# One opening block: modulation, first norm, latent projection and the splits of the first head's inputs

## The chip, the cores and the metric

The kernel runs on one core of one Trainium2 chip. The metric is the device time of one execution in microseconds (us). TensorE (PE, its weight loads PEld), VectorE (DVE), ScalarE (ACT), GpSimd (POOL) and the DMA queues fed by SyncE (SPq) each run their own instruction stream; they meet through semaphores.

## What is computed

Two layers over 1024 tokens of width 256, each an attention and a mixture of experts, all with adaptive normalisation. The part that matters here is the head of layer 0:

```python
mod = (_silu(L0_c) @ L0_wmod).reshape(L0_c.shape[0], 6, 1, -1)
sa, ca, ga, sb, cb, gb = (mod[:, 0], mod[:, 1], mod[:, 2], mod[:, 3], mod[:, 4], mod[:, 5])
ga = (2 * (ga >= 0) - 1) * jnp.maximum(jnp.abs(ga), 0.25)
gb = (2 * (gb >= 0) - 1) * jnp.maximum(jnp.abs(gb), 0.25)
h = _layernorm(x, axis=-1) * (1 + ca) + sa
x = x + ga * _L0_attn_ref(h, ...)
...
# _L0_attn_ref: 16 heads of 128
q = (x @ wq).reshape(B, T, H, Dh)
c_kv = x @ w_down                      # the latent, 128 wide
kv_up = (c_kv @ w_up).reshape(B, T, H, 2 * Dh)
q, k = _apply_rope(q, 0), _apply_rope(k, 0)
# causal softmax attention, then @ wo
```

What follows (the second norm, the experts of layer 0, layer 1) starts from x after this attention.

## The kernel before

The program is a sequence of blocks. At the end of a block all engines meet at a barrier, and the next block's instructions start behind it.

1. `modulation` (L60): SyncE loads `c_col`, the whole `wmod` (1.5 MB), the whole `x_res` (1 MB), constants, then `wo`, `wv_t`, `mask_w` and the rope table. ScalarE makes `s_col` = silu(c). VectorE copies each column of it to a 128x128 tile `s_wide`, so that PE's product with `wmod` gives the modulation row repeated on all 128 partitions: three banks of 512 columns, 12 PE instructions (a float32 product is two instructions). VectorE takes the statistics of the eight token tiles (`tile_stats`, L128), copies the three banks to `modv`, and `finish_modulation` (L48) makes 1 + scale and the gates out of it in five instructions.
2. `norm_turned` (L192): PE turns the scale and shift rows to columns (L225), ScalarE takes the square root of the variances, VectorE normalises tile by tile (L250), PE turns each tile (L233), ScalarE and VectorE each fold scale and shift into one half of the features on the way out of PSUM (L218, L240) to `hT` (its buffer is named `tok_T` in the trace).
3. `latent` (L261): `ckvT` = w_down.T @ hT in float32, 8 PE instructions on 512 columns, and `ckv`, the same turned.
4. `attention0` (L294): a front part and then, from the first line of L440, the steps of 16 heads in a fixed order (`steps`, L355). The front part splits `hT`, `ckvT` and the first head's weights into a high and a low fp32r part, multiplies `wv_t` and `wo` head by head into `wo` (L484 on PE, the copies L591 on ScalarE), and makes the first head's q and k in four units of 512 columns (`project`, L413): PE writes a unit into `pj_ps`, VectorE multiplies it with the rope table (`rope_first`, `rope_second`: L496, L497, L500), GpSimd adds (L600), ScalarE rounds to the high part (L544), GpSimd subtracts for the low part (L610). All units use the single bank `pj_ps`, so PE starts unit n when VectorE has read unit n-1. The first step of a head waits for units 0 and 1 (`qk_split` 2) and, for the first head, for all eight copies of L591.
5. `output0` (L651) is the block after the last head.

## Time and profile before

| | us |
|---|---|
| median of 3 runs | 882.89 (882.44 to 886.66) |
| the profiled execution, own time | 884.58 |
| its span | 882.6 |
| first attention step on PE (L440) | 61.2 from the span's start |
| output0 starts | 435.8 |

The rows of the section below are of two kinds. A windows row gives a stretch and the busy time of each engine in it with the granted clock of TensorE (1.00 is 2.4 GHz, 0.50 is 1.2 GHz) and the DMA rate. A timeline row gives start, duration, engine, line, operation, output and inputs, and in brackets how long the engine had been idle and what released it; "x3" is three merged instructions.

### The profile page before, as it was taken

The numbers are of one execution on the slowest core, as the hardware profiler recorded it, in microseconds if no ns is written. First come the engines' busy times: TensorE is split into PE (matmuls) and PEld (weight loads), VectorE is DVE, ScalarE is ACT, GpSimd is POOL, SyncE is SP. The second block draws the span as 40 slices with busy tenths as digits, with TensorE's granted clock in tenths as the row PEclk, the third lists the DMA queues.
The fourth block names the chain that finished last, engine by engine and source line by source line (L and its number), as shares of the span: only waits on it lengthen the run. The fifth ranks groups of instructions, "written<-read, shape, count | busy, mean of one in ns | idle before, by whom it ended". The sixth has DMA issues, their size and how long they took to land. (4 is left out here: it accounts for less than half of the span.)

```text
span 882.6 us, 15620 instructions
## 1 busy us (share of the span) xinstructions
PE 773.4 (88%) x5202; PEld 658.6 (75%) x5216; DVE 557.2 (63%) x1300; ACT 376.6 (43%) x805; POOL 371.5 (42%) x369
## 2 busy tenths in 40 slices
PE   4869999999999999999989838993597976999996
PEld 1448899888998989999889625663286855888885
DVE  4457777777777777776378477757545843545444
ACT  1346566665666656666633222221433232222221
POOL 0157777777777777776200022112201303534431
PEclk9779999999999999999999869997597985999998
DMA  8000000000000000000110527971101001121101
GB/s 333 18 10 10 10 10 9 9 9 9 9 9 9 9 9 9 1 1 1 34 58 25 191 85 226 263 229 47 46 1 65 1 2 36 42 62 42 48 21 48
DMA packets 23289, 45.35 MB, mean 51 GB/s; under 512 B 4304, under 2 KB 15952, under 8 KB 22608
## 3 DMA queue, kind: packets, MB, share of 16 engines
q1 hardware_dynamic: 22480, 42.71, 15.2%
q0 software_dynamic: 768, 2.10, 0.9%
q8 instruction: 25, 0.41, 0.2%
q14 instruction: 16, 0.13, 0.0%
HBM read 42.70 MB, written 2.10 MB: 51 GB/s over the span
## 5 line engine op out<-in xcount | busy, mean ns | idle before, releaser
L463 PE MATMUL o_ps<-wv_t,ckv 128*128 128x128 f32 x1152 | 152.1, 277 | 4.7 <-DVE outT L527 4.7
L463 PEld LDWEIGHTS o_ps<-wv_t,ckv 128*128 128x128 f32 x1152 | 138.5, 192 | 10.9 <-issue 10.5
L619 POOL TENSOR_SCALAR wide<-wide,rinv 128x128 f32<-128x128 f32 (+7 forms) x128 | 96.1, 750 | 102.6 <-DVE rinv L512 102.6
L578 ACT ACTIVATE wide<-s_ps,nmax 128x128 f32<-128x128 f32 (+7 forms) x128 | 95.0, 742 | 50.1 <-DVE nmax L519 48.6
L519 DVE CUSTOM_DVE_ANT_0 s_ps<-s_ps,mask_w 128x128 f32<-128x128 f32 (+7 forms) x128 | 96.8, 756 | 12.3 <-PE s_ps L440 9.4
L610 POOL TENSOR_TENSOR qk_lo<-ckvT,qk_hi 128x512 fp32r<-128x512 f32 x64 | 82.2, 1285 | 9.1 <-ACT qk_hi L544 9.1
L453 PE MATMUL t_ps<-ident,wide 128*128 128x128 f32 x576 | 83.8, 272 | 1.6 <-POOL wide L619 1.4
L600 POOL TENSOR_TENSOR ckvT<-tok_T 128x512 f32<-128x512 f32 x64 | 82.6, 1291 | 3.0 <-DVE tok_T L500 3.0
L565 ACT ACTIVATE wv_t<-t_ps 128x512 f32<-128x512 f32 (+3 forms) x128 | 66.0, 515 | 40.8 <-PE t_ps L453 40.1
L440 PE MATMUL s_ps<-qk_hi 128*128 128x256 f32 (+2 forms) x192 | 76.3, 397 | 3.0 <-ACT wo L591 3.0
L453 PEld LDWEIGHTS t_ps<-ident,wide 128*128 128x128 f32 x576 | 69.2, 140 | 12.2 <-POOL wide L619 2.8
L527 DVE COPY outT<-o_ps 128x128 f32 (+1 forms) x128 | 37.1, 290 | 46.8 <-PE o_ps L463 46.1
L440 PE MATMUL s_ps<-qk_hi,qk_lo 128*128 128x256 f32 (+2 forms) x192 | 65.9, 343 | 0.0
L440 PE MATMUL s_ps<-qk_lo,qk_hi 128*128 128x256 f32 (+2 forms) x192 | 65.6, 342 | 0.0
L544 ACT ACTIVATE qk_hi<-ckvT 128x512 fp32r<-128x512 f32 x64 | 40.4, 632 | 56.0 <-POOL ckvT L600 56.0
L496 DVE TENSOR_TENSOR tok_T<-pj_ps,table 128x512 f32<-128x512 f32 x64 | 44.0, 687 | 18.1 <-POOL ckvT L600 9.2
L1693 DVE TENSOR_TENSOR e_glu<-e_sil,up_ps 128x512 f32<-128x512 f32 x28 | 19.2, 687 | 56.8 <-PE up_ps L1629 56.8
L1135 POOL DMA_INDIRECT e_slots_x<-h_rows,e_number x16 | 16.4, 1022 | 72.9 <-DVE e_number L1094 72.6
L1629 PE MATMUL up_ps<-h_hi,wu_hi 128*128 128x512 f32 x112 | 44.7, 400 | 1.7 <-PEq L1438 1.7
L500 DVE TENSOR_TENSOR tok_T<-pj_ps,table 64x512 f32<-64x512 f32 x64 | 43.8, 684 | 1.9
L497 DVE TENSOR_TENSOR tok_T<-pj_ps,table 64x512 f32<-64x512 f32 x64 | 44.3, 692 | 0.9
L1629 PE MATMUL up_ps<-h_hi,wu_lo 128*128 128x512 f32 x112 | 44.4, 397 | 0.0
(284 smaller groups left out, 1864.9 us busy)
## 6 DMA issues: line engine op xcount, KB each, us to landing
e_up<-in_w_up SPq DMA_DIRECT2D x16, 768.0 KB, 5.3
e_dn<-in_w_dn SPq DMA_DIRECT2D x16, 384.0 KB, 6.4
wu<-in_w_up SPq DMA_DIRECT2D x14, 320.0 KB, 3.0
wo<-in_wo_p SPq DMA_DIRECT2D x1, 2048.0 KB, 10.3
w_qk<-in_wq_split SPq DMA_DIRECT2D x16, 128.0 KB, 2.2
wd<-in_w_dn SPq DMA_DIRECT2D x14, 128.0 KB, 2.1
wmod<-in_L_wmod SPq DMA_DIRECT2D x1, 1536.0 KB, 6.3
wide<-in_wmod_p SPq DMA_DIRECT2D x1, 1536.0 KB, 6.1
```

The source lines that it names most:

```text
L440: mm = pe.matmul(s_ps[i % 2][:, bank, 0:top - lo], q[u][:, 0, i * P:(i + 1) * P], k[u][:, 1, lo:top], start=(m == 0), stop=(m == 2), skip_ ...
L453: mm = pe.transpose(t_ps[j][:, (kb % 4) * P:(kb % 4 + 1) * P], probs[tp % 4][:, kb * P:(kb + 1) * P], ident[:])
L463: mm = pe.matmul(o_ps[:, 0:P], ckv[:, kb, :], probsT[tv % 2][:, kb, :], start=(kb == 0), stop=(kb == tv))
L496: dve.tensor_tensor(rope_a[j % 2], pj_ps[:], rope[:, 0, half(j)], ALU.mult)
L497: dve.tensor_tensor(rope_b[j % 2][0:P // 2], pj_ps[P // 2:P, :], rope[P // 2:P, 1, half(j)], ALU.mult)
L519: dve.tensor_tensor_reduce(view, view, mask, -DH ** -0.5, 3e38, ALU.add, ALU.min, nmax[:, i % 4:i % 4 + 1]).then_inc(max_done, 1)
L565: act.activation(probsT[tp % 2][:, 0:w, :], t_ps[0][:, 0:w * P].rearrange("p (a c) -> p a c", a=w), ACT.Copy).then_inc(t_copied[0], 1)
L578: act.activation(out, view, ACT.Exp, bias=nmax[:, i % 4:i % 4 + 1], scale=-1.0, accum_out=rowsum[:, i % 4:i % 4 + 1]).then_inc(exp_done, 1)
L600: pool.tensor_tensor(rope_r[j % 2], rope_a[j % 2], rope_b[j % 2], ALU.add).then_inc(rope_done, 1)
L610: pool.tensor_tensor(qk_lo[u][:, j % 2, half(j)], rope_r[j % 2], qk_hi[u][:, j % 2, half(j)], ALU.subtract).then_inc(qk_split, 1)
L619: pool.tensor_scalar(p, p, rinv[:, t1 % 4:t1 % 4 + 1], 1.0, ALU.mult, ALU.mult).then_inc(norm_done, 1)
L1629: mm = pe.matmul(out[:], w[b][:, cols], h[:, k, toks], start=(k == 0 and n == 0), stop=(k == KD - 1 and n == 2))
```

## The change

Blocks 1 to 3 become one block, `opening`, and parts of the front of `attention0` move into it.

- Loads: `wmod` comes in two parts (columns 0 to 511 first, the other 1024 after the first head's weights), `x_res` in two halves of four tiles. `wmod` and the normalised tiles `h` lie in parts of `outT`, which is free at that time. The first head's `w_qk` is loaded here. The rope table comes ahead of `wo` and `wv_t`.
- Columns: scale and shift for the first norm come as columns directly, from eight products (16 instructions) of a 128x128 piece of `wmod` with one column of `s_col`. The row products of bank 0 follow behind them, those of banks 1 and 2 stand after each half's latent. `finish_modulation` moves to the start of VectorE's part of `output0`.
- Tokens in two halves: statistics, square root and reciprocal for four tiles; GpSimd normalises them (before: VectorE); PE turns them into one bank per feature half and token half; the folds are then one instruction of 512 columns on ScalarE and one on VectorE.
- Splits: the high part of `hT` on ScalarE, the low part half on GpSimd and half on VectorE, `w_down` split too, and the latent from fp32r products (six per token half at 512 columns).
- Front of `attention0`: the four units of the first head go to four different banks (`pj_ps`, `o_ps`, `t_ps[0]`, `t_ps[1]`), all ahead of the L484 products, and the high parts of q and k stand at places 0, 1, 2 and 4 between the eight copies into `wo` (before: 4 to 7).

```diff
+                sp.dma_start(wmod[:, :, 0:512], wmod_d[:, :, 0:512]).then_inc(w0_loaded, 16)
+                sp.dma_start(x_res[:, 0:4, :], x_d[:, 0:4, :]).then_inc(x_loaded[0], 16)
...
+                act.wait_ge(const_loaded, 32)
+                for b in range(2):
+                    act.wait_ge(norm_sems.mv, 4 * b + 4)
+                    act.activation(std[:, 4 * b:4 * b + 4], mv[:, 4 * b:4 * b + 4, 1], ACT.Sqrt, bias=eps_col[:]).then_inc(std_done, 1)
...
+                    act.activation(tok.hT_hi[:, :, half(b)], tok_T[:, :, half(b)], ACT.Copy).then_inc(hi_done, 1)
...
+                        for k in range(KD):
+                            mm = pe.matmul(col_ps[:, KD * j + i:KD * j + i + 1], wmod[:, k, (KD * j + i) * P:(KD * j + i + 1) * P], s_col[:, 0, k:k + 1],
+                                           start=(k == 0), stop=(k == KD - 1))
+                mm.then_inc(cols_ready, 1)
+                pe.wait_ge(wide_done, KD)
+                rows(0)
...
+                pe.wait_ge(down_lo_done, 1)
+                latent(0)
+                turn_latent(0)
+                pe.wait_ge(w1_loaded, 16)
+                pe.wait_ge(cols_done, 2)
+                rows(1)
+                latent(1)
+                turn_latent(1)
+                pe.wait_ge(mod_copied, 1)
+                rows(2)
...
+                    pool.wait_ge(rstd_done, 2 * b + 2)
+                    for t in range(4 * b, 4 * b + 4):
+                        pool.tensor_scalar(h[:, t, :], x_res[:, t, :], neg_mean[:, t:t + 1], rstd[:, t:t + 1], ALU.add, ALU.mult).then_inc(norm_sems.h, 1)
+                pool.wait_ge(down_hi_done, 1)
+                pool.tensor_tensor(down_lo[:], w_down[:], down_hi[:], ALU.subtract).then_inc(down_lo_done, 1)
+                for b in range(2):
+                    pool.wait_ge(hi_done, b + 1)
+                    pool.tensor_tensor(tok.hT_lo[:, 0, half(b)], tok_T[:, 0, half(b)], tok.hT_hi[:, 0, half(b)], ALU.subtract).then_inc(lo0_done, 1)
...
+                    out = (pj_ps, o_ps, t_ps[0], t_ps[1])[j] if first else pj_ps
...
-                    if n >= 4:
-                        high_qk(0, n - 4, n - 4)
+                    if n in (0, 1, 2, 4):
+                        j = min(n, 3)
+                        high_qk(0, j, j)
...
+                finish_modulation(dve, modv[0][:].rearrange("p (a b d) -> p a b d", a=2, b=3), gneg, gsign, gate_step)
+                dve.wait_ge(gate_step, 5)
                 dve.wait_ge(hi_done, 1)
                 dve.tensor_tensor(wo_lo[:], wo[:], wo_hi[:], ALU.subtract).then_inc(lo_done, 1)
```

Three places show the new order. First VectorE at the start. Before, from the last tile's statistics to the columns (`mod_ps` are the row banks, `gneg` and `gsign` belong to the gates):

```order
L132 BN_AGGR mv<-stats 128x2 [waits ln_stats]
L114 COPY modv0<-mod_ps0 128x512 [waits mod_ready]
L114 COPY modv0<-mod_ps1 128x512 [waits mod_ready]
L114 COPY modv0<-mod_ps2 128x512 [waits mod_ready]
L51 TENSOR_SCALAR modv0<-modv0 128x2x256 [waits mod_copied]
L52 TENSOR_SCALAR gneg<-modv0 128x512
L53 TENSOR_SCALAR gsign<-modv0 128x512
L55 TENSOR_TENSOR gneg<-gneg,modv0 128x512 [waits gate_step]
L57 SCALAR_TENSOR_TENSOR modv0<-gsign,gneg 128x2x256 [waits gate_step]
L74 UNCONDITIONAL_BRANCH
L236 UNCONDITIONAL_BRANCH [waits barrier_Pool_Activation_PE_DVE_SP_release]
L244 COPY ln0_cols<-ln0_col_ps 128x4 [waits ln_cols]
```

And now, from the columns to the first half's reciprocal:

```order
L215 COPY op_cols<-op_col_ps 128x2 [waits op_cols_ready]
L216 TENSOR_SCALAR op_cols<-op_col_ps 128x2
L268 BN_STATS stats<-x_res 128x6 [waits op_x_loaded0]
L270 BN_AGGR mv<-stats 128x2 [waits ln_stats]
L268 BN_STATS stats<-x_res 128x6
L270 BN_AGGR mv<-stats 128x2 [waits ln_stats]
L268 BN_STATS stats<-x_res 128x6
L270 BN_AGGR mv<-stats 128x2 [waits ln_stats]
L268 BN_STATS stats<-x_res 128x6
L270 BN_AGGR mv<-stats 128x2 [waits ln_stats]
L222 TENSOR_SCALAR op_neg<-mv 128x4 [waits ln_mv]
L224 RECIPROCAL op_rstd<-op_std 128x4 [waits op_std_done]
```

The columns now stand ahead of the statistics, and the copies and the gates are gone from here. Second, PE at the start of `attention0`. Before:

```order
L484 MATMUL s_ps0<-wo,wv_t 128x256 [waits late_loaded]
L484 MATMUL s_ps0<-wo,wv_t 128x256 x3
L484 MATMUL s_ps1<-wo,wv_t 128x256 x2
L422 MATMUL pj_ps<-hT_hi,w_hi0 128x512 [waits a0_w_split,a0_x_lo]
L423 MATMUL pj_ps<-hT_hi,w_lo0 128x512
L424 MATMUL pj_ps<-hT_lo,w_hi0 128x512
L422 MATMUL pj_ps<-hT_hi,w_hi0 128x512
L423 MATMUL pj_ps<-hT_hi,w_lo0 128x512
L424 MATMUL pj_ps<-hT_lo,w_hi0 128x512
```

And now:

```order
L526 MATMUL pj_ps<-hT_hi,w_hi0 128x512 [waits a0_w_split]
L527 MATMUL pj_ps<-hT_hi,w_lo0 128x512
L528 MATMUL pj_ps<-hT_lo,w_hi0 128x512
L526 MATMUL pj_ps<-hT_hi,w_hi0 128x512
L527 MATMUL pj_ps<-hT_hi,w_lo0 128x512
L528 MATMUL pj_ps<-hT_lo,w_hi0 128x512
L526 MATMUL o_ps<-ckvT_hi,w_hi0 128x512
L527 MATMUL o_ps<-ckvT_hi,w_lo0 128x512
L528 MATMUL o_ps<-ckvT_lo,w_hi0 128x512
L526 MATMUL t_ps0<-hT_hi,w_hi0 128x512
L527 MATMUL t_ps0<-hT_hi,w_lo0 128x512
L528 MATMUL t_ps0<-hT_lo,w_hi0 128x512
```

The units stand first and in a row, with no wait between them. Third, ScalarE in the same place. Before (`x_hi` work first, then four copies, then units and copies in turn):

```order
L581 ACTIVATE hT_hi<-tok_T 128x2x512
L550 ACTIVATE w_hi0<-w_qk 128x384 [waits a0_w_ready]
L583 ACTIVATE ckvT_hi<-ckvT 128x512
L584 ACTIVATE hT_hi<-tok_T 128x2x512
L585 ACTIVATE ckvT_hi<-ckvT 128x512
L550 ACTIVATE w_hi1<-w_qk 128x384 [waits a0_w_ready]
L591 ACTIVATE wo<-s_ps0 128x512 [waits a0_wov_ready] x2
L591 ACTIVATE wo<-s_ps1 128x512 [waits a0_wov_ready] x2
L544 ACTIVATE qk_hi0<-ckvT 128x512 [waits a0_rope_done]
L591 ACTIVATE wo<-s_ps0 128x512 [waits a0_wov_ready]
```

And now:

```order
L640 ACTIVATE w_hi1<-w_qk 128x384 [waits a0_w_ready]
L634 ACTIVATE qk_hi0<-ckvT 128x512 [waits a0_rope_done]
L677 ACTIVATE wo<-s_ps0 128x512 [waits a0_wov_ready]
L634 ACTIVATE qk_hi0<-ckvT 128x512 [waits a0_rope_done]
L677 ACTIVATE wo<-s_ps0 128x512 [waits a0_wov_ready]
L634 ACTIVATE qk_hi0<-ckvT 128x512 [waits a0_rope_done]
L677 ACTIVATE wo<-s_ps1 128x512 [waits a0_wov_ready] x2
L634 ACTIVATE qk_hi0<-ckvT 128x512 [waits a0_rope_done]
L677 ACTIVATE wo<-s_ps0 128x512 [waits a0_wov_ready] x2
L677 ACTIVATE wo<-s_ps1 128x512 [waits a0_wov_ready] x2
L668 ACT_TABLE_LOAD
```

Four copies now stand behind the last high part, before it was one.

## Rows read from the trace of the kernel before

**Rows 1.** Windows: stretch; PE, PEld, DVE, ACT, POOL busy; PEclk; DMA share; GB/s

```profile
8.14:14.00 5.86, 5.86 (x7) 2.52 (x8) 2.54 (x11) 0.00 (x0) 0.00 (x0) 1.00 1.12 400
...
20.30:28.30 8.00, 5.56 (x20) 2.81 (x20) 5.89 (x18) 5.10 (x10) 0.00 (x0) 0.53 0.20 83
28.55:34.50 5.95, 5.92 (x7) 2.52 (x8) 0.69 (x1) 0.00 (x0) 0.00 (x0) 0.50 0.00 0
...
61.93:65.40 3.47, 3.47 (x11) 2.89 (x11) 1.48 (x6) 1.94 (x6) 0.46 (x2) 0.52 0.02 5
...
85.00:107.00 22.00, 21.70 (x154) 19.86 (x153) 16.50 (x41) 14.03 (x31) 15.60 (x16) 1.00 0.04 10
```

**Rows 2.** Timeline of modulation and of the norm's start

```profile
8.14 8.33 PE L101 MATMUL mod_ps<-wmod,s_wide 128*128 128x512 f32 x12 [8.14 <-DMA wmod<-in_L_wmod]
...
11.29 0.43 DVE L130 BATCH_NORM_STATS2 stats<-x_res 128x6 f32<-128x256 f32 x1 [7.30 <-DMA x_res<-in_L_attn_x]
...
15.54 1.85 DVE L114 COPY modv<-mod_ps 128x512 f32<-128x512 f32 x3
17.43 0.43 DVE L51 TENSOR_SCALAR modv<-modv 128x512 f32<-128x512 f32 x1
...
19.29 0.69 DVE L57 SCALAR_TENSOR_TENSOR modv<-gsign,gneg 128x512 f32<-128x512 f32 x1
20.26 1.28 ACT L213 ACT_TABLE_LOAD   x1 [16.66 <-PEq L74]
...
20.30 0.63 PE L225 MATMUL ln_col_ps<-ident,modv 128*128 128x128 f32 x4 [3.83 <-PEq L74]
...
21.89 0.20 DVE L246 RECIPROCAL ln_rstd<-ln_std 128x8 f32<-128x8 f32 x1 [0.76 <-ACT ln_std L213]
```

**Rows 3.** Timeline of the latent's end

```profile
35.23 0.69 DVE L285 COPY ckvT<-lat_ps 128x512 f32<-128x512 f32 x1 [2.17 <-PE lat_ps L273]
...
35.98 0.66 PE L278 MATMUL lat_ps<-ident,ckvT 128*128 128x128 f32 x4 [0.35 <-DVE ckvT L285]
```

**Rows 4.** Timeline of the front of attention0: splits, first projection, rope, copies, first step

```profile
37.56 1.06 ACT L581 ACTIVATE hT_hi<-tok_T 128x1024 fp32r<-128x1024 f32 x1 [0.29 <-PEq L267]
...
41.77 0.47 PE L422 MATMUL pj_ps<-hT_hi,w_hi 128*128 128x512 f32 x1 [1.37 <-POOL w_lo L605]
...
43.01 0.40 PE L424 MATMUL pj_ps<-hT_lo,w_hi 128*128 128x512 f32 x1
...
44.77 2.04 ACT L591 ACTIVATE wo<-s_ps 128x512 f32<-128x512 f32 x4
44.94 0.99 POOL L605 TENSOR_TENSOR w_lo<-w_qk,w_hi 128x384 fp32r<-128x384 f32 x1 [0.47 <-ACT w_hi L550]
...
46.34 0.68 DVE L500 TENSOR_TENSOR tok_T<-pj_ps,table 64x512 f32<-64x512 f32 x1
...
47.10 1.29 POOL L600 TENSOR_TENSOR ckvT<-tok_T 128x512 f32<-128x512 f32 x1 [1.17 <-DVE tok_T L500]
...
50.36 1.27 POOL L600 TENSOR_TENSOR ckvT<-tok_T 128x512 f32<-128x512 f32 x1
...
60.02 0.63 ACT L544 ACTIVATE qk_hi<-ckvT 128x512 fp32r<-128x512 f32 x1 [2.04 <-POOL ckvT L600]
...
61.19 0.39 PE L440 MATMUL s_ps<-qk_hi 128*128 128x256 f32 x1 [2.97 <-ACT wo L591]
```

**Rows 5.** Timeline, a VectorE subtraction beside one of GpSimd

```profile
42.09 2.38 POOL L631 TENSOR_TENSOR hT_lo<-tok_T,hT_hi 128x1024 fp32r<-128x1024 f32 x1 [0.47 <-ACT hT_hi L584]
...
42.57 2.45 DVE L532 TENSOR_TENSOR ckvT_lo<-ckvT,ckvT_hi 128x512 fp32r<-128x512 f32 x1 [0.40 <-ACT ckvT_hi L585]
```

**Rows 6.** Timeline of an attention step: PE's float32 products, GpSimd on 256 columns

```profile
89.06 1.86 PEld L463 LDWEIGHTS o_ps<-wv_t,ckv 128*128 128x128 f32 x16 [0.23 <-issue]
...
90.06 0.48 POOL L619 TENSOR_SCALAR wide<-wide,rinv 128x256 f32<-128x256 f32 x1 [2.02 <-DVE rinv L512]
```

**Rows 7.** Timeline of output0's start on VectorE

```profile
439.48 4.42 DVE L751 TENSOR_TENSOR wo_lo<-wo,wo_hi 128x4096 fp32r<-128x4096 f32 x1 [3.95 <-ACT wo_hi L690]
```

More of the change, by code:

```diff
@@ L95, in _, with rows, latent @@
             @block.tensor
             def _(pe):
-                pe.wait_ge(wmod_loaded, 16)
+                def rows(n):
+                    for k in range(KD):
+                        mm = pe.matmul((col_ps if n == 1 else mod_ps)[:], s_wide[:, k, :], wmod[:, k, n * 512:(n + 1) * 512],
+                                       start=(k == 0), stop=(k == KD - 1))
+                    mm.then_inc(mod_ready, 1)
+                def latent(b):
+                    pe.wait_ge(lo0_done, b + 1)
+                    pe.wait_ge(lo1_done, b + 1)
+                    for k in range(KD):
+                        for n, (w, x) in enumerate(((down_hi, tok.hT_hi), (down_lo, tok.hT_hi), (down_hi, tok.hT_lo))):
+                            mm = pe.matmul(lat_ps[b][:], w[:, k, :], x[:, k, half(b)], start=(k == 0 and n == 0), stop=(k == KD - 1 and n == 2))
+                    mm.then_inc(lat_ready, 1)
@@ L119 @@
+    norm_sems.norms += 1
+    norm_sems.tiled += 1
+    return sems
 class NormSems:
@@ L648, in __init__, with output0 @@
         self.ones_b, self.before_b = sb("ones_b", [P, P], BF16), sb("before_b", [P, P], BF16)
-def output0(nc, src, done_sems, norm_sems, stats, mv, outT, wo, gate, x_res, scale, shift, routing, ident, eps_col):
+def output0(nc, src, done_sems, norm_sems, stats, mv, modv, outT, wo, gate, x_res, scale, shift, routing, ident, eps_col):
     with ExitStack() as ctx:
```

249 lines of the change are left out of this document (141 added, 108 removed).

## The prediction, on record before the changed kernel was timed

> **What bounds the kernel now.** I read the windows first, to see which engine fills which stretch, then the timeline of the first 62 us, then single rows for prices. From the first attention step on, PE is the bound: 21.70 of 22 us in a steady stretch [rows 1]. Nothing in the change touches that part, so what counts is when it starts: 61.19 us [rows 4]. Ahead of it no engine is full. The opening is a chain of hand-overs through four blocks: wmod lands at 8.14, x_res at 11.29, statistics to 15.54, copies and gates on VectorE to 19.98 (19.29 + 0.69), a table load and the square root to 22.09 (21.89 + 0.20) [rows 2], turns and folds to 28.3, then the latent, whose PE part runs at the low clock (0.50) for 5.95 us [rows 1], up to the start of attention0's work at 37.56 [rows 4]. The second piece, 37.56 to 61.19, is 23.6 us: splits, four units through one bank, eight copies [rows 4]. I work out both pieces anew; the difference is the gain.
>
> **The opening after the change.** All times from the span's start; each step takes its duration from the nearest row.
> 1. First part of wmod: 1 MB less lies ahead of it than before, at the 400 GB/s of [rows 1] 2.6 us, so 8.14 - 2.6 = 5.5. The first half of x_res has 1.5 MB less ahead: 11.29 - 3.9 = 7.4, not late.
> 2. Sixteen one-column products. No row shows one. Low end: the four turns at the low clock took 0.63, 0.16 each [rows 2], so 2.5 us; high end: sixteen float32 products on 128 columns took about 2.0 us at full clock [rows 6], twice that at the low clock, 4.0. PE after idling runs low: the first wmod products came every 0.85 us (seven in 5.86, while the record says 1.00), the later ones every 0.43 [rows 1, 2]. I take 3.2, the middle: columns at 8.7, and 9.1 after VectorE's two small reads.
> 3. Statistics of four tiles: eight took 15.54 - 11.29 = 4.25 [rows 2], so 2.1: 11.2. The order shows that ScalarE's table load waits for them too, so table load, square root and reciprocal follow in full, 22.09 - 20.26 = 1.8 [rows 2]: 13.0.
> 4. Second half: VectorE 2.1 more for statistics, then 0.7 for negation, square root and reciprocal (the table is loaded): 15.8. GpSimd's normalising, four tiles at 0.48 [rows 6]: 17.7. Does it slow the statistics beside it? No row has that pair. The bounds are 0 and the 1.9 us of GpSimd's own time; I take 0, since VectorE's reads of 512 columns kept their 0.68 to 0.69 beside GpSimd in the front of attention0 [rows 4], and keep 1.9 for the range.
> 5. Folds of the first half (0.7) and its high part (1.06 [rows 4]) on ScalarE end near 17.8, beside that. GpSimd then has w_down's low part, about 0.7 (0.99 for 384 columns [rows 4]), and its half of the low part, 1.28 as the 512-column operations of [rows 4]: 19.7. VectorE takes the other half at the same moment. In [rows 5] such a VectorE subtraction took 2.45 instead of about 0.6, ending 0.55 after GpSimd's: the two take turns. That adds 0 to 0.6; I take 0.5: 20.2.
> 6. Now PE is the chain. Latent of half 0, six fp32r products: 0.25 each at full clock ((43.01 - 41.77)/5 [rows 4]), 0.43 at the low one, where I expect PE, since it did little from 12 to 20: 2.6, to 22.8. Copy 0.8 and turns 0.65 [rows 3]: 24.2. Row products of bank 1, four at 0.85, going over to 0.43 when PE has been busy for about as long as in [rows 2]: 2.9, to 27.1. Latent of half 1 at full clock 1.5, copy 0.8, turns 0.6: 30.0. Bank 2: 1.8. ScalarE's copy 0.6 and the barrier 0.3: 32.7.
> So attention0 starts at 32.7 instead of 37.56: **4.9 us earlier**. Its moved work (first weights, splits) is in there. Of the opening's own loads, the rest of wmod ends near 13 and the last, wv_t, near 24 at 400 GB/s: hidden, by 8 us.
>
> The Trainium skill (SBUF — State Buffer, "Who interferes with whom") says that VectorE and GpSimd hold one port pair by turns, and that a VectorE instruction with two SBUF inputs contends with a GpSimd one that reads SBUF while one with at most one input outside the fast modes does not. By it step 4 costs 0 and not up to 1.9, and the shared low part in step 5 saves nothing against one engine doing both. [Rows 5] agree on the second; no row here shows the first.
>
> **The front of attention0 after the change**, from its start S. PE's first unit: six products, 1.6 with its latency. VectorE's three reads, 3 x 0.69: S + 3.8. From there GpSimd is the chain: from one addition to the next is 50.36 - 47.10 = 3.26 us [rows 4] (addition, rounding on ScalarE, subtraction). The bank is no longer waited for. Unit 1's subtraction ends at S + 10.3, the second head's weights take 1.0, units 2 and 3 are added by S + 15.8 (11.3 + 3.26 + 1.27). The last rounding, 0.65: S + 16.5. Behind it stand four copies, before one: four took 2.04 [rows 4]. S + 18.6 against 23.6 before: **5.0 us**. What is late next is ScalarE with those copies; GpSimd's last subtraction ends at S + 17.8 and is hidden. If the copies went ahead of the last unit, another 1.5 us would come free.
>
> **Output0.** The five gate instructions, 19.98 - 17.43 = 2.55 us [rows 2], now stand ahead of wo_lo, where VectorE was idle 3.95 us waiting for ScalarE [rows 7]: hidden, with 1.4 to spare. Without that cover they would cost 2.55.
>
> **Sum.** 4.9 + 5.0 = 9.9 us. The profiled execution took 884.6 and would take 874.7; the median 882.9 becomes **873.0**. The heads, output0 and all that follows shift as they are.
>
> **Rivals.**
> A. PE stays at the low clock through the whole opening. For it: the clock was at 0.53 in the 8 us of turns although PE counts 5.56 us busy there, and at 0.50 in the 5.95 of the latent [rows 1]; the new chain has gaps for a copy after each latent. Price: bank 1's last two products (0.8), latent 1 (1.1), turns and bank 2 (1.9), and the first unit of attention0 (1.1): 4.9. The gain is then 5.0, the time 877.9.
> B. The opening is shorter than I think: products of one column at the low end (0.7), the wmod part earlier (0.5), PE at the full clock from the first latent (1.1 + 1.2). Against it: PE idles before that latent. Gain 13.4: 869.5.
> C. The change of order does not pay in the opening: GpSimd and VectorE block each other in step 4 as well (1.9) and A holds too. Gain 3.1: 879.8, within what a measurement can tell from no change.
> D. Slower. TensorE's clock in the later stages falls at other places. After the waits at the first step it was low for 3.47 us (61.93 to 65.40 at 0.52) [rows 1], which costs half of that, 1.7. If the earlier start put the later short stages out of step, so that nine more such falls came than before, 15 us would be lost: 888. It decides from six falls on, which eat the gain. Against it: those stages keep their order and durations, and the steady heads have no wait long enough.
>
> **How the numbers follow.** My sum, 871 to 876 with the spread of the unknown prices: 0.52. A 0.20, B 0.14, C and its like 0.09, D 0.05. The range takes in the first three nearly whole: 868.5 to 878.5 leaves out D, C and the tails. A measurement of this kernel can tell about 0.5%, 4.4 us, from no change, so the bound lies at 878.5: faster 0.86, same 0.09, slower 0.05.
>
> **What would show it.** In the changed profile the column products' first and last start (step 2: 5.5 and 8.5); the start of the first latent near 20 (steps 3 to 5); 0.43 a product in the first latent and about 0.25 in the second (step 6, or A); the second table load directly behind the fourth tile's statistics; attention0's first product at 32.7; first step on PE near 51.3 with four copies right ahead of it; wo_lo in output0 starting right behind wo_hi. Wrong would be: statistics of the second half slower than 0.53 a tile (C), a first step before 48 or after 56, or a steady head that takes another time than before (D).

## The result and the profile after

The changed kernel takes **879.68 us** (median; 879.27 to 881.18), the kernel before 883.36 (882.15 to 887.87): a ratio of 0.9947 with an interval of 0.9931 to 0.9964. In a second measurement it was 877.59 against 883.38, ratio 0.9933 (0.9913 to 0.9952). The change gains 0.5 to 0.7%, 3.7 to 5.8 us. I had forecast 873.0 with a range of 868.5 to 878.5, a gain of 9.9: the direction held, the size did not. The first median lies outside the range, the second just inside it.

The profiled execution of the changed kernel took 879.65 (span 877.7). TensorE's rows of its opening, from the timeline (start, duration, engine, line, operation, and in brackets the idle time and what ended it), answer to [rows 2] and [rows 3]:

```profile
6.38 3.54 PE L187 MATMUL op_col_ps<-s_col,outT 128*128 128x1 f32 x16 [6.38 <-DMA outT<-in_L_wmod]
9.78 3.34 PE L164 MATMUL op_mod_ps<-outT,s_wide 128*128 128x512 f32 x4
15.02 2.21 PE L196 MATMUL op_turn<-ident,outT 128*128 128x128 f32 x8 [1.89 <-POOL outT L242]
17.57 2.30 PE L196 MATMUL op_turn<-ident,outT 128*128 128x128 f32 x8 [0.34 <-POOL outT L242]
21.60 0.77 PE L173 MATMUL op_lat<-hT_hi,down_hi 128*128 128x512 f32 x1 [1.73 <-POOL hT_lo L247]
22.16 0.63 PE L173 MATMUL op_lat<-hT_hi,down_lo 128*128 128x512 f32 x1
22.59 0.63 PE L173 MATMUL op_lat<-hT_lo,down_hi 128*128 128x512 f32 x1
...
25.28 1.11 PE L179 MATMUL op_turn<-ident,ckvT 128*128 128x128 f32 x4 [0.79 <-DVE ckvT L233]
26.19 3.60 PE L164 MATMUL op_col_ps<-outT,s_wide 128*128 128x512 f32 x4
28.82 1.20 PE L173 MATMUL op_lat<-hT_hi,down_hi 128*128 128x512 f32 x1
29.86 0.39 PE L173 MATMUL op_lat<-hT_hi,down_lo 128*128 128x512 f32 x1
30.09 0.39 PE L173 MATMUL op_lat<-hT_lo,down_hi 128*128 128x512 f32 x1
...
32.47 1.88 PE L164 MATMUL op_mod_ps<-outT,s_wide 128*128 128x512 f32 x4
35.30 0.47 PE L526 MATMUL pj_ps<-hT_hi,w_hi 128*128 128x512 f32 x1 [0.94 <-PEq L108]
```

Read the starts, since the ends of matmuls are modelled. The first latent's products follow each other at 0.43 us (22.16 to 22.59), the second's at 0.23 (29.86 to 30.09). Between them stand bank 1's rows, 3.60 us for four, where the same four take 1.88 at 32.47. So TensorE's clock rose from the low level (1.2 GHz) to the full one only behind bank 1's rows. The windows' granted clock says the same (0.50 is the low level, 1.00 the full one; the columns are stretch; length, PE, PEld, DVE, ACT, POOL busy; granted clock, DMA share, GB/s):

```profile
21.60:27.00 5.40, 4.61 (x11) 3.04 (x12) 2.12 (x3) 1.84 (x3) 2.56 (x2) 0.50 0.24 93
28.82:35.30 6.48, 4.75 (x17) 2.34 (x15) 1.38 (x2) 2.31 (x4) 0.00 (x0) 0.94 0.00 0
```

VectorE, ScalarE and GpSimd in the same opening, from the timeline:

```profile
10.10 0.42 DVE L268 BATCH_NORM_STATS2 stats<-x_res 128x6 f32<-128x256 f32 x1
...
12.40 1.28 ACT L136 ACT_TABLE_LOAD   x1 [8.80 <-DVE mv L270]
13.70 0.30 ACT L136 ACTIVATE op_std<-mv,eps_col 128x4 f32<-128x4 f32 x1
...
14.12 0.40 DVE L268 BATCH_NORM_STATS2 stats<-x_res 128x6 f32<-128x256 f32 x1
14.32 2.17 POOL L242 TENSOR_SCALAR outT<-x_res,op_neg,op_rstd 128x256 f32<-128x256 f32 x4 [13.86 <-DVE op_rstd L224]
...
14.65 0.39 DVE L268 BATCH_NORM_STATS2 stats<-x_res 128x6 f32<-128x256 f32 x1
...
19.34 1.03 DVE L230 TENSOR_TENSOR hT_lo<-tok_T,hT_hi 128x512 fp32r<-128x512 f32 x1 [1.19 <-ACT hT_hi L145]
...
19.78 1.72 POOL L247 TENSOR_TENSOR hT_lo<-tok_T,hT_hi 128x512 fp32r<-128x512 f32 x1
```

The front's end, which answers to [rows 4]: four copies into `wo`, and the first attention step behind them.

```profile
51.71 2.04 ACT L677 ACTIVATE wo<-s_ps 128x512 f32<-128x512 f32 x4
...
53.81 0.58 PE L544 MATMUL s_ps<-qk_hi 128*128 128x256 f32 x1 [1.86 <-ACT wo L677]
```

And `output0` on VectorE, answering to [rows 7]: the gates end, and `wo_lo` still waits 1.15 us for ScalarE.

```profile
430.67 0.69 DVE L57 SCALAR_TENSOR_TENSOR modv<-gsign,gneg 128x512 f32<-128x512 f32 x1
432.51 4.43 DVE L839 TENSOR_TENSOR wo_lo<-wo,wo_hi 128x4096 fp32r<-128x4096 f32 x1 [1.15 <-ACT wo_hi L776]
```

To see where a lead is lost, the table takes marks out of the timeline: attention0's first product (S), the first step, the start of `output0`, of the routing block (first load of `e_sel`), the first reload of `e_up`, the start of layer 1 and the first store to `out`. Times in us from the span's start; the last two columns are stages worked out from them.

| profile | S | first step | output0 | routing | reload | layer 1 | out | front | routing to reload |
|---|---|---|---|---|---|---|---|---|---|
| before | 37.58 | 61.19 | 435.80 | 493.69 | 532.98 | 611.91 | 876.70 | 23.61 | 39.29 |
| after | 35.30 | 53.81 | 428.76 | 486.75 | 529.04 | 607.34 | 871.87 | 18.51 | 42.29 |
| lead of after | 2.28 | 7.38 | 7.04 | 6.94 | 3.94 | 4.57 | 4.83 | 5.10 | -3.00 |

The lead is 7.4 at the first step, stands at 6.9 after the sixteen heads and `output0`, and drops by 3.0 inside the routing block, whose code the change does not touch. The windows of exactly that stage and of the one behind it (stretch; length, then PE, PEld, DVE, ACT, POOL busy with counts; granted clock, DMA share, GB/s), before:

```profile
493.69:532.98 39.29, 24.46 (x206) 15.54 (x208) 25.69 (x70) 9.80 (x25) 7.27 (x7) 0.70 0.48 152
532.98:611.91 78.93, 67.25 (x717) 48.34 (x728) 53.09 (x124) 18.50 (x66) 15.33 (x15) 0.95 0.66 199
```

and after:

```profile
486.75:529.04 42.29, 27.79 (x206) 17.36 (x208) 26.16 (x70) 9.83 (x25) 7.27 (x7) 0.62 0.45 141
529.04:607.34 78.30, 67.45 (x717) 47.94 (x728) 52.69 (x123) 18.50 (x65) 15.35 (x15) 0.94 0.66 201
```

The same 206 matmuls are busy for 3.3 us more, VectorE, ScalarE and GpSimd for nearly the same, and the granted clock is 0.62 instead of 0.70. The work is the same; TensorE's clock was not. This is one profile of each kernel; the last experiment shows how much of the 3.0 belongs to the kernels.

### The profile page after: what moved, and what is told of

Read it like the earlier page. It is cut to its first block and busy times, and to the rows that moved or that the text cites. A ratio compares the mean times of both kernels' runs of the same rounds, so it can differ in the third digit from the quotient of the medians.

```text
span 877.7 us, 15625 instructions
## 1 busy us (share of the span) xinstructions
PE 775.1 (88%) x5218; PEld 662.1 (75%) x5232; DVE 550.7 (63%) x1288; ACT 376.7 (43%) x804; POOL 377.5 (43%) x379
## 5 line engine op out<-in xcount | busy, mean ns | idle before, releaser
L686 POOL TENSOR_TENSOR ckvT<-tok_T 128x512 f32<-128x512 f32 x64 | 82.7, 1292 | 15.1 <-DVE tok_T L596 15.1
L557 PEld LDWEIGHTS t_ps<-ident,wide 128*128 128x128 f32 x576 | 69.1, 140 | 12.3 <-POOL wide L705 2.9
L592 DVE TENSOR_TENSOR tok_T<-pj_ps,table 128x512 f32<-128x512 f32 x61 | 41.9, 687 | 16.0 <-POOL ckvT L686 9.0
L1223 POOL DMA_INDIRECT e_slots_x<-h_rows,e_number x16 | 16.4, 1024 | 74.4 <-DVE e_number L1182 74.1
L1717 PE MATMUL up_ps<-h_lo,wu_hi 128*128 128x512 f32 x112 | 44.3, 395 | 0.0
L596 DVE TENSOR_TENSOR tok_T<-pj_ps,table 64x512 f32<-64x512 f32 x61 | 41.7, 684 | 1.8
```

The costliest lines, as they stand in the source:

```text
L557: mm = pe.transpose(t_ps[j][:, (kb % 4) * P:(kb % 4 + 1) * P], probs[tp % 4][:, kb * P:(kb + 1) * P], ident[:])
L592: dve.tensor_tensor(rope_a[j % 2], x[:], rope[:, 0, half(j)], ALU.mult)
L686: pool.tensor_tensor(rope_r[j % 2], rope_a[j % 2], rope_b[j % 2], ALU.add).then_inc(rope_done, 1)
L1717: mm = pe.matmul(out[:], w[b][:, cols], h[:, k, toks], start=(k == 0 and n == 0), stop=(k == KD - 1 and n == 2))
```

## The experiments

Theory 1: the missing gain behind the first step is lost to TensorE's clock in routing. Theory 2, its rival: something in the changed kernel (a buffer, a DMA, a different order) makes the stage itself longer. Theory 3, for the opening: bank 1's rows and the latents are late since PE comes to them at the low clock.

**Idle TensorE time filled, in both kernels.** The same extra products, on data that is at hand, go into a bank whose contents are not used. The first two calls of `fill` are 256-column float32 products in the routing block, behind the position products and behind the turns; the others are 512-column bf16 products ahead of the first steps of the experts.

```diff
+                fill(4)
                 pe.wait_ge(place_done, 1)
...
+                fill(5)
...
+                    if b < 0:
+                        fill(6 if b == -AHEAD else 3)
...
+                    if b == -1:
+                        fill(9)
```

> The kernel before, with extra products on TensorE (into a bank nobody reads) in the idle stretches of the routing block and of the first steps of the experts of layer 0: nine float32 products of 256 columns and 24 bf16 products of 512. Clock theory (of the 7.4 us that the changed kernel leads by at the first attention step, some 3 are lost between the start of the routing block and the first expert weights because TensorE stands longer at the low clock there): with TensorE kept busy the stretch from the first load of the routing block to the first reload of expert weights (39.3 us before, 42.3 in the changed kernel) takes the same time in both kernels, within 0.5 us, and no more than 38 to 40. Rival (something of the changed kernel itself, its buffers or semaphores, makes that stretch longer): it stays about 3 us longer in the changed kernel with the extra products too.

> The changed kernel with the same extra products. Clock theory: the stretch from the routing block's first load to the first reload of expert weights is within 0.5 us of that of the kernel before with the same products, and the two differ in total time by 6 to 7.4 us, where without them it is 3.7. Rival: the stretch stays 3 us longer and the totals differ by 3.7 to 5.

On one chip, where the kernel before took 885.95 (883.63 to 888.59), the kernel before with the fill took 882.1 (880.66 to 883.52), ratio 0.9953 (0.9929 to 0.9976), and the changed one with the fill 874.21 (873.49 to 875.99), ratio 0.9865 (0.9839 to 0.9891). The stage in the profile of the first:

```profile
493.89:532.15 38.26, 31.86 (x244) 20.25 (x247) 25.73 (x70) 9.80 (x25) 7.26 (x7) 0.87 0.53 156
```

and of the second:

```profile
487.64:525.98 38.34, 31.85 (x244) 20.48 (x247) 25.72 (x70) 9.80 (x25) 7.25 (x7) 0.87 0.52 156
```

By the code 39 matmul instructions are added (18 float32, and 21 bf16 where the expectation says 24); the trace shows 38 of them. With them the stage is shorter than without, and equal in both kernels to 0.1 us. Theory 2 falls: with the clock held up, nothing in the changed kernel makes the stage longer. Between the two filled kernels the change gains 882.1 - 874.2 = 7.9 us, more than the 6 to 7.4 expected; in their profiles 6.92 stand at the first step (61.28 against 54.36). That is more than the 3.7 to 5.8 without the fill, but the intervals barely part, so how much of the total the clock behind the first step takes from this change is not settled by these runs.

**The first step delayed on purpose.** ScalarE makes four (delay2) or eight (delay4) copies of 512 columns more, ahead of the last four copies into `wo`; everything behind comes later by that and is otherwise the changed kernel. The diff is delay2's; delay4 has `range(8)`.

```diff
+                    if n == 4:
+                        for i in range(4):
+                            act.activation(outT[:, 12 + i // 2, i % 2 * 512:i % 2 * 512 + 512], ckvT_hi[:, 0:512], ACT.Copy)
```

> The changed kernel with four more copies of 512 columns on ScalarE ahead of the first attention step (their output is overwritten later). They move the first step from 53.8 to 55.9. If a lead passes through unchanged, the total grows by 2.0. Clock theory: the time from output0 on depends on where its start falls, so the total grows by something else, anywhere between -1 and +5, with the routing stretch away from 42.3 and TensorE's mean granted clock there changed.

> As the last one with eight copies: first step at 57.9, 4.1 later. A lead that passes through unchanged gives +4.1. Clock theory: again something else, and the two delays together are not on one line through zero.

delay2: 880.39 (878.28 to 881.87), ratio 0.9923 (0.9895 to 0.9951) against the same 885.95. delay4: 884.27 (880.81 to 887.17), ratio 0.9983 (0.9964 to 1.0001). The fronts are 20.58 and 22.66 us long, 2.1 more for each four copies, so ScalarE's copies are the front's end. A lead passed on unchanged would have cost 2.1 and 4.2 us in the totals. Against the changed kernel's ratios (0.9947 and 0.9933), delay4 costs 3.2 to 4.4 us; delay2 shows no cost, though its interval leaves room for 2. So the totals do not tell a lead that passes through from one that does not. The routing stage stayed at 42.46 and 42.28, although delay4 reaches it at 489.59, 4 us ahead of the first profile of the kernel before. Giving the lead away did not restore 39.3 in these two profiles. A surprise came in `output0`: it took 56.46 and 56.47 instead of 57.99, which gives back 1.5 of the delay. Why is not settled.

**The front with one bank and the old order.** The splits stay in the opening block; the units go back to `pj_ps` alone, between the products for `wo`, and the high parts to places 4 to 7.

```diff
-                    out = (pj_ps, o_ps, t_ps[0], t_ps[1])[j] if first else pj_ps
-                    if not first:
-                        pe.wait_ge(ab_done, n)
+                    out = pj_ps
+                    wait_pos(pe, ab_done, n)
...
-                for j in range(4):
-                    project(0, 0, j, j)
...
+                    if 3 <= n < 7:
+                        project(0, 0, n - 3, n - 3)
...
-                    if n in (0, 1, 2, 4):
-                        j = min(n, 3)
-                        high_qk(0, j, j)
+                    if n >= 4:
+                        high_qk(0, n - 4, n - 4)
```

> The changed kernel's opening block with the front of attention0 in the old manner: the first head's units through the one bank pj_ps, at the places 3 to 6 between the products of wv_t and wo, and the high parts at places 4 to 7 on ScalarE. It prices the two halves of the change apart. By the sum (front worth 5.0 us, GpSimd the chain in the new one): the front takes about 22 us instead of 18.5 and the first step stands near 57.5; the old 23.6 held also the splits that the opening has taken over, some 4 us up to the first projection, so part of the 5.0 belongs to that move. Rival (the four banks are worth nothing, the whole 5 us came from the moved splits): 18.5 to 19.5.

874.61 against 883.46 in one execution each. This and the next three runs have one execution per kernel, and executions of the kernel before lay between 879.46 and 888.59, so their totals prove little; read their stages. The front is 19.65 us from its first product (33.02) to the first step (52.67): four banks and the new order are worth 19.65 - 18.51 = **1.1 us**, and the rest of the front's gain, 23.61 - 19.65 = 4.0, is the splits that have left it (3.2 to 3.5 against the 22.82 to 23.10 of the kernel before's other profiles). The expectation was about 22 and missed; its rival, 18.5 to 19.5, was nearly right. In this execution S came at 33.02, with an opening whose code is that of the changed kernel (35.30): bank 1's rows ran at 1.88 for four here and not at 3.60:

```profile
25.63 1.88 PE L164 MATMUL op_col_ps<-outT,s_wide 128*128 128x512 f32 x4
```

**TensorE kept busy through the opening.** 128-column float32 products into a bank that the latent overwrites later: eight behind bank 0's rows, one behind each turned tile, six ahead of the latent.

```diff
                 rows(0)
+                fill(8)
...
                     mm.then_inc(turned, 1)
+                    fill(1)
+                fill(6)
```

> The changed kernel with 22 small float32 products (128 columns, two instructions each) on TensorE behind the first row products, between the turns and ahead of the first latent, into a bank that the second latent overwrites. Clock theory of the opening (TensorE at the low clock from 21.6 to 29.6 costs about 3 us): with TensorE kept busy the products of the first latent come every 0.23 us instead of 0.43 and the bank 1 products every 0.43 instead of 0.85, and attention0 starts at 32 instead of 35.3. Rival (VectorE, ScalarE and GpSimd set the end, TensorE is no chain): it starts within 0.5 us of 35.3.

872.77 (against 883.46 in one execution each), S at 31.59 instead of 35.30. TensorE's rows in this profile:

```profile
21.28 0.47 PE L177 MATMUL op_lat<-hT_hi,down_hi 128*128 128x512 f32 x1 [0.42 <-issue]
21.59 0.40 PE L177 MATMUL op_lat<-hT_hi,down_lo 128*128 128x512 f32 x1
21.82 0.40 PE L177 MATMUL op_lat<-hT_lo,down_hi 128*128 128x512 f32 x1
...
24.20 1.88 PE L164 MATMUL op_col_ps<-outT,s_wide 128*128 128x512 f32 x4
```

The first latent follows at 0.23 a product and bank 1's rows take 1.88. Extra work that nobody needs moved S forward by 3.7 us, of which 0.3 is `wmod` landing earlier in this execution (6.06 instead of 6.38): theory 3 holds. Profiles with the unedited opening reached S 26.8 to 29.6 us behind the first column product, this one 25.5.

**Statistics ahead of the columns.** VectorE reads the columns behind the first half's statistics, which need only `x_res`.

```diff
-                dve.wait_ge(cols_ready, 1)
-                dve.tensor_copy(cols[:, 1, :], col_ps[:, 0:KD]).then_inc(cols_done, 1)
-                dve.tensor_scalar(cols[:, 0, :], col_ps[:, KD:2 * KD], 1.0, None, ALU.add).then_inc(cols_done, 1)
...
+                    if b == 0:
+                        dve.wait_ge(cols_ready, 1)
+                        dve.tensor_copy(cols[:, 1, :], col_ps[:, 0:KD]).then_inc(cols_done, 1)
+                        dve.tensor_scalar(cols[:, 0, :], col_ps[:, KD:2 * KD], 1.0, None, ALU.add).then_inc(cols_done, 1)
```

> The changed kernel with VectorE's two reads of the columns behind the first four tiles' statistics instead of ahead of them. VectorE was idle from 4.0 to 10.0 us waiting for the columns. Theory (the columns' product is on the chain up to the first latent, and x_res is there earlier): statistics start when the first half of x_res lands, about 7.5, everything up to the first latent comes about 2 us earlier, less what the low clock gives back, attention0 at 33 to 34. Rival (x_res lands no earlier than the columns are ready): nothing changes.

875.84 (against 883.46). The statistics start at 7.96 instead of 10.10, the first latent at 19.60 instead of 21.60, S at 33.99 instead of 35.30. The columns, not `x_res`, had held the chain up to the first latent for 2 us. S gained 1.3: the other 0.7 was lost behind the first latent, where half of the second latent ran at 0.43 here.

**Rows where TensorE waits anyway.** Bank 1's rows behind bank 0's, bank 2's ahead of the first latent, and ScalarE's copy of bank 0 ahead of `down_hi` to free the bank.

```diff
                 rows(0)
+                pe.wait_ge(w1_loaded, 16)
+                pe.wait_ge(cols_done, 2)
+                rows(1)
...
+                pe.wait_ge(mod_copied, 1)
+                rows(2)
                 pe.wait_ge(down_lo_done, 1)
                 latent(0)
                 turn_latent(0)
-                pe.wait_ge(w1_loaded, 16)
-                pe.wait_ge(cols_done, 2)
-                rows(1)
                 latent(1)
                 turn_latent(1)
-                pe.wait_ge(mod_copied, 1)
-                rows(2)
```

> The changed kernel with the row products of bank 1 right behind bank 0's and those of bank 2 ahead of the first latent, bank 0's copy ahead of the folds on ScalarE. They leave the chain between the latents (3.6 us and 1.9 us of products) for a place where TensorE was idle (13.1 to 15.0 and 19.9 to 21.6). Theory: attention0 starts 3 to 5 us earlier, at 30.5 to 32.5. Rival (the second part of wmod lands too late, or the products push the turns back by as much): no more than 1 us.

871.8 (against 883.46), S at 29.05, 6.25 us earlier than in the changed kernel (0.4 of it by `wmod` landing at 6.00) and more than the 3 to 5 expected. The end of the opening and the start of `attention0` in this profile:

```profile
13.55 1.98 PE L164 MATMUL op_col_ps<-outT,s_wide 128*128 128x512 f32 x4 [0.71 <-DMA outT<-in_L_wmod]
...
19.07 1.88 PE L164 MATMUL op_mod_ps<-outT,s_wide 128*128 128x512 f32 x4
21.22 0.47 PE L173 MATMUL op_lat<-hT_hi,down_hi 128*128 128x512 f32 x1 [0.26 <-issue]
...
29.05 0.47 PE L526 MATMUL pj_ps<-hT_hi,w_hi 128*128 128x512 f32 x1 [1.92 <-PEq L108]
29.36 0.55 PE L527 MATMUL pj_ps<-hT_hi,w_lo 128*128 128x512 f32 x1
29.71 0.63 PE L528 MATMUL pj_ps<-hT_lo,w_hi 128*128 128x512 f32 x1
30.13 0.63 PE L526 MATMUL pj_ps<-hT_hi,w_hi 128*128 128x512 f32 x1
```

The rows fill the waits, and they also keep the clock up for both latents. The price stands at the end: ahead of 29.05 TensorE now idles 1.92 us, the clock falls right behind (0.56 granted from 29.05 to 32.70), the units go at 0.43 for a while, and this front is 19.46 us long instead of 18.51. In "best" below the same 1.92 us of idling are followed by a granted clock of 1.00 (27.92 to 32.00) and a front of 18.29; in best_fill, with the same opening and front, the units ran low and the front took 19.56. So the longer front comes from the clock, and the gap alone does not decide whether it falls.

**The last rounding behind seven copies** (`if n in (0, 1, 2, 7)` instead of 4), **all edits together**, and **all with the fill**. "best" adds to these edits a square root of one column that makes ScalarE load its table while it idles:

```diff
                 act.wait_ge(const_loaded, 32)
+                act.activation(idle_col[:], eps_col[:], ACT.Sqrt)
```

> The changed kernel itself, once more, beside the three others of this run. If the time lost in routing hangs on when the clock of TensorE changes and not on the order of instructions, the stage from the first routing load to the first reload of e_up again takes 41 to 42.5 us here, and the total comes out 2 to 5 us below the kernel before (ratio 0.994 to 0.998). The opening ends (attention0's first product) anywhere from 33 to 36.5 us, as bank 1's row products find the low or the full clock.

> One edit on the changed kernel: ScalarE rounds the fourth unit behind seven of the eight copies into wo, not behind four. My prediction said that 1.5 us would come free. If the three copies behind the last rounding are what the first attention step waits for, the step comes 17.0 us behind the front's first product instead of 18.5, and the total falls by up to 1.5. The rival: the copies wait for PE's products into wo, or the last rounding then waits behind a copy, and the front stays at 18.0 to 18.5.

> All that the single edits showed, on the changed kernel: statistics of the first half ahead of the columns, ScalarE's square-root table loaded ahead of the wait, row products of bank 1 ahead of the turns and of bank 2 ahead of the first latent, and the last rounding behind seven copies. If the gains add up (table 1.3, statistics first 1.3, rows early 6.2, rounding 1.5), attention0's first product stands at 25 to 27, the first attention step at 43 to 45, and the total at 0.980 to 0.985 of the kernel before. The rival: GpSimd's normalising of the second half is then what the latents wait for, the first product stays at 28 to 29 and the ratio at 0.985 to 0.988.

> The kernel of the last run with idle TensorE time in routing and ahead of the experts filled by products into a spare bank (no result depends on them). If the clock is the reason, the stage from the first routing load to the first reload of e_up takes 38.3 us instead of 39.4 to 42.3, the expert stage behind it 0 to 2 us less, and the total falls by 2 to 5 us against the kernel without the fill, to 0.974 to 0.981 of the kernel before. If the clock were not the reason, both stages keep their times or grow by the added products.

All four on one chip, the kernel before at 883.38 (879.46 to 887.92):

| kernel | us | ratio | S | first step | routing to reload |
|---|---|---|---|---|---|
| changed, again | 877.59 (875.64 to 879.24) | 0.9933 (0.9913 to 0.9952) | 35.55 | 54.05 | 41.88 |
| act_late | 876.38 (875.12 to 878.93) | 0.9918 (0.9887 to 0.9950) | 35.18 | 53.46 | 41.86 |
| best | 870.99 (866.57 to 874.86) | 0.9867 (0.9833 to 0.9901) | 27.92 | 46.21 | 39.53 |
| best_fill | 868.06 (866.42 to 868.35) | 0.9823 (0.9794 to 0.9851) | 29.07 | 48.63 | 38.29 |

act_late: the front shrank to 18.28, not to 17.0. ScalarE's rows show why:

```profile
48.36 2.04 ACT L677 ACTIVATE wo<-s_ps 128x512 f32<-128x512 f32 x4
51.10 0.60 ACT L677 ACTIVATE wo<-s_ps 128x512 f32<-128x512 f32 x1 [0.70 <-PE s_ps L580]
51.59 0.62 ACT L634 ACTIVATE qk_hi<-ckvT 128x512 fp32r<-128x512 f32 x1
52.81 0.60 ACT L677 ACTIVATE wo<-s_ps 128x512 f32<-128x512 f32 x1 [0.59 <-PE s_ps L580]
```

The copies now wait for TensorE's products, which need a free bank out of two, which the copies free. The 1.5 us that I said would come free are 0.2.

best: S at 27.92 and a ratio of 0.9867, close to the numbers of the rival in its expectation, though not by its mechanism. GpSimd had the first half normalised by 12.4 and the second by 15.1, but the turns wait behind bank 0's and bank 1's rows in TensorE's order:

```profile
9.44 3.76 PE L166 MATMUL op_mod_ps<-outT,s_wide 128*128 128x512 f32 x4
13.23 1.98 PE L166 MATMUL op_col_ps<-outT,s_wide 128*128 128x512 f32 x4
15.06 1.91 PE L201 MATMUL op_turn<-ident,outT 128*128 128x128 f32 x16
```

The edits that bring the statistics forward and the one that puts rows ahead of the turns compete for the same time, and do not add up: S is 7.6 earlier than in after_again, where the 1.3 of stats_first, the 6.25 of rows_early and the table load's 1.28 would have made 8.8. Both its expected S (25 to 27) and its expected ratio (0.980 to 0.985) were missed. best_fill has the lowest ratio, 0.9823, with an interval that overlaps that of best (0.9794 to 0.9851 against 0.9833 to 0.9901), so a gain of the fill on top of the edits is not shown; 0.974 to 0.981 had been expected. In its profile the opening was 1.2 us longer than in that of best, and the units of the first head went at the low clock; against after_again its lead is 5.4 us at the first step and 3.6 in the stage. It also spreads least: 1.9 us between its lowest and highest time, against 8.3 for best.

**Whose loss is the 3 us?** So far the kernel before had one profile, with the stage at 39.29, and the changed one had it at 42.29 and 41.88. Three more profiles of the kernel before and one of the changed kernel, unedited:

> The kernel before, profiled once more. If the 3 us that the changed kernel lost in routing belong to the kernels, the stage from the first routing load to the first reload of e_up takes 39.3 us here, as in the first profile. If they belong to the execution, it takes 39.3 in some executions and 42 in others, and the total goes with it: about 882 or about 886.

> The kernel before, a third profile: same question, 39.3 us for the stage by the one theory, 39.3 or about 42 by the other.

> The kernel before, a fourth profile: same question, 39.3 us for the stage by the one theory, 39.3 or about 42 by the other.

> The changed kernel, a third profile. If its order of instructions sets the loss, the stage takes 41.9 to 42.3 us, as in its two first profiles; if the execution does, 39.4 can appear here, with a total of about 875.

| profile | us | S | first step | routing to reload | first step to out |
|---|---|---|---|---|---|
| before | 884.58 | 37.58 | 61.19 | 39.29 | 815.51 |
| before_2 | 882.75 | 37.19 | 60.01 | 39.40 | 814.86 |
| before_3 | 882.39 | 36.48 | 59.49 | 41.88 | 815.02 |
| before_4 | 882.03 | 36.09 | 59.19 | 41.83 | 814.98 |
| after | 879.65 | 35.30 | 53.81 | 42.29 | 818.06 |
| after_again | 876.65 | 35.55 | 54.05 | 41.88 | 814.82 |
| after_3 | 877.70 | 34.47 | 52.95 | 42.28 | 816.96 |

The kernel before meets both levels too. Its long stage looks like that of the changed kernel (before_3, the stage and the one behind it):

```profile
492.22:534.10 41.88, 28.74 (x208) 16.91 (x208) 26.14 (x70) 9.82 (x25) 7.25 (x7) 0.59 0.49 143
534.10:609.65 75.55, 65.72 (x729) 47.51 (x728) 52.68 (x123) 18.45 (x65) 15.32 (x15) 0.97 0.65 208
```

What the long stage loses (2.6) the next one gives back here: 75.55 instead of 78.93; in the changed kernel's first profile that one stayed at 78.30. The expectation that the total goes with the stage (882 or 886) failed: the two long stages stand in the two fastest executions, and from the first step to `out` all four profiles of the kernel before lie within 0.7 us. after_again, with a long stage, has 814.82 there as well. So a long stage costs the end anything between nothing and 3 us, by what the stages behind it do.

The 3 us are no property of the changed kernel; they are one outcome of the clock that either kernel can meet, and the first pair of profiles showed it on one side only. The edited kernels with an untouched routing block show the same: 39.4 to 39.5 in front_old, rows_early and best, 41.8 to 42.5 in delay2, delay4, warm, stats_first and act_late, all built on the changed kernel. Theory 1 therefore holds for the stage, and only in part for the total: that the changed kernel loses the clock where the kernel before does not is not shown. What stays is that the short and the long stage do the same work at a granted clock of 0.70 and of 0.58 to 0.63, and that both kernels have the same stage when the fill holds the clock up. Whether the changed kernel meets the long stage more often (three of three here, two of four before) is open with so few profiles; from the first step to the end the changed kernel took 816.6 on the mean of three and the kernel before 815.1 on the mean of four, with single profiles from 814.8 to 818.1.

## Why the prediction was wrong

The predicted median was 873.0, the measured one 879.68. The 6.7 us between them have three parts, by the profiled execution:

- **2.5 us: the first step stood at 53.81, not at 51.3.** All of it is the opening.
- **2.5 us: "the heads, output0 and all that follows shift as they are".** The heads took 0.3 more, `output0` 0.1 more, the stage in routing 3.0 more, the experts behind it 0.6 less, and the rest 0.3 less: the lead fell from 7.38 to 4.83. This is the pair that was profiled first; in the means of four and three profiles the loss behind the first step is 1.5 (816.6 against 815.1).
- **1.7 us: the profiled execution of before was a long one.** It took 884.58, the median was 882.89, and I moved my gain from the one to the other unchanged. But part of what made it long lay in the very stretch I was costing: its first step at 61.19 is the latest of four profiles (59.19 to 61.19). Against their mean, 59.97, the changed kernel's 53.60 (mean of three) is a gain of 6.4, not of the 7.4 of the first pair.

By the means, then, the change gained 6.4 us up to the first step and gave back 1.5 behind it: 4.9, where I had 9.9. The steps that failed are steps 1, 2 and 6 of the opening, which were sized too short, and the sentence that everything behind the first step shifts as it is.

The opening, step by step. Step 1: `wmod`'s first part landed at 6.38, not 5.5 (5.89 to 6.86 in other profiles). Step 2: the sixteen column products took 3.54, 0.22 each, near the 3.2 taken and inside the bounds; VectorE had both reads by 10.1, 1.0 late in sum. stats_first shows that the order, not the size, was what to look at: the statistics could have run 2 us earlier. Step 3: right, table load, root and reciprocal behind the fourth tile, and as long as taken (12.3 to 14.1). Step 4: right on the disputed point. The statistics of the second half went at 0.53 a tile (14.12 to 14.65) beside GpSimd's normalising, and rival C's 1.9 did not appear; GpSimd's tiles took 0.54 instead of 0.48 (2.17 for four, in both halves). Step 5: right in its size. GpSimd's half of the low part took 1.72 instead of 1.28, beside VectorE's half: turn-taking of 0.44 where I took 0.5. VectorE's half took 1.03, but it began beside GpSimd's subtraction for `w_down`, which ends at 19.83; in the second token half the same pair took 0.73 and 1.73. VectorE alone would have had both halves of the low part near 20.7 (an estimate: twice 0.69 from 19.34) and not at 21.50; that was not tried. The first latent started at 21.60 instead of 20.2, by what steps 1, 2 and 4 had added.

The Trainium skill (SBUF — State Buffer, "Who interferes with whom") says that a VectorE instruction with at most one SBUF input, outside its fast two-port modes, leaves GpSimd alone, and that one with two contends with a GpSimd instruction that reads SBUF. These rows agree with both: 0.53 a tile beside GpSimd as without it, and 1.72 against 1.28 for the subtraction.

Step 6 failed in its size: I had the clock rise in the middle of bank 1's rows (2.9 us) and the latent's turns at 0.65. That 0.65 is a price at full clock, though I had TensorE at the low one. The same misreading stands in step 2, where I call the 0.63 of [rows 2] turns at the low clock. Windows of the kernel before put 0.94 and 1.00 beside these two, and 0.50 beside the four turns that take 1.11:

```profile
20.30:20.93 0.63, 0.63 (x4) 0.39 (x4) 0.00 (x0) 0.63 (x1) 0.00 (x0) 0.94 1.00 416
22.59:23.70 1.11, 1.11 (x4) 0.68 (x4) 0.97 (x4) 0.32 (x1) 0.00 (x0) 0.50 0.00 0
...
35.98:36.64 0.66, 0.66 (x4) 0.42 (x4) 0.00 (x0) 0.29 (x1) 0.00 (x0) 1.00 0.00 0
```

In the changed kernel the turns took 0.9 at the low clock, and bank 1's four products lasted from 26.19 to about 29.6 (the second product of the latent, 29.86, less its 0.23), 3.4 us. With 0.3 more in the first latent and its copy, that is the other 1.1 of the opening's 2.6. Other executions of this same opening code put S at 33.02 (front_old) to 36.41 (delay2), 0.6 of it by the landing of `wmod` and the rest by the clock: a single number for S, to a tenth, promised more than that allows. Rival C's number, 879.8, is the nearest to the result, and that is luck: it is made of 1.9 us of blocking in step 4, which did not appear, and of A, the low clock through the whole opening. A (877.9) happened in part only: the first latent, its turns and bank 1's rows ran low, the second latent and bank 2 at full clock.

The front was right in its size: 18.51 against 18.6, with four copies right ahead of the first step. Of the 5.0, front_old gives 1.1 to the four banks and their order and the rest to the splits that had moved. The remark on 1.5 us that "would come free" was wrong: 0.2 in act_late. The step `output0` was right: the gates were hidden.

Rival D named the right mechanism for the stages behind the first step and mis-sized it. It priced a fall of the clock at 1.7 us, needed six of them to matter, stood at 0.05 and as a case apart. In the runs the routing stage alone differs by 2.4 to 3.0 us between its two lengths, in both kernels, and what reaches the end of that is between nothing (the kernel before) and 3 us, so it belonged into the spread of every case. My range of 10 us was built out of the unknown prices of the opening alone.

## What to carry to other kernels

Between a short first stage and a long tail, a gain made early may reach the end only in part, as TensorE's clock in the later stages decides: read the granted clock of each later stage that waits often, and put a few us of spread on the sum for each, before and after. Take the kernel before in more than one profile before costing a stretch of it, because the profiled execution may be long in just that stretch. And where TensorE must wait for another engine, move products that are needed later into the wait: here it brought the end of the opening 6.25 us forward, by the waits filled and by the clock kept up.

## What the runs showed of the hardware

- A float32 product of one column is two instructions of 0.22 us each (3.54 or 3.55 for 16 in every profile). That lies between the 0.16 that a turn of 128 columns took at full clock and the 0.28 at the low one. At which level they ran is not certain: the granted clock says 1.00 from 6.38 to 9.92, but it says 1.00 for bank 0's rows behind them too, and those came at the 0.85 of the low level.
- Work that nobody needs can shorten a kernel: 39 matmul instructions more in one stage, and 882.1 instead of 885.95 for the kernel before (ratio 0.9953, 0.9929 to 0.9976); 22 small products in the opening, and S at 31.59 instead of 35.30.
- After an idle gap of 1.92 us between two blocks (rows_early) the units' products began at 0.31 us apart and went over to 0.43 with the third: the clock can fall just behind a wait, when the work is already running again. Behind the same gap in "best" it did not fall (0.23 apart, granted clock 1.00).
- The opening's clock differs between executions of the same instructions: bank 1's rows took 3.60 in one profile and 1.88 in another (front_old).
- The routing stage takes 39.3 to 39.5 us in some executions and 41.8 to 42.5 in others, with the same instructions, at a granted clock of 0.70 and 0.58 to 0.63.
- `output0` took 57.9 to 58.0 us in nearly all profiles, 59.0 in front_old, and 56.5 with the first step 2 or 4 us later. What decides this was not tried.
